# A graph layer on one core: 26 batches of dense edges and 208 gathered groups in place of 23 and 231, and units before products within a step

## The chip, the core and the metric

The kernel runs on one core of a Trainium2 chip. Its engines work side by side and are tied together by semaphores: TensorE (PE) multiplies matrices into PSUM, VectorE (DVE) and ScalarE (ACT) work elementwise, GpSimd (POOL) issues the indirect DMAs that gather rows, SyncE (SP) issues the other DMAs. The metric is the device time of one execution in microseconds, lower is better.

## The reference

A graph of 6250 nodes with 128 features and 206,250 directed edges of three types, sorted by destination. `h` is the layer-normed input after a relu. Each edge sends `relu(W_e[type] h[src] + b_e[type])`, summed by destination and type; each node then applies the matrix of its own type.

```python
h = jnp.maximum(_layernorm(x, axis=-1), 0.0)
src = node_feature[edge_src]                       # node_feature is h
parts = [jax.nn.relu(node_feature)]
for t in range(n_types):                           # 3
    msg = jax.nn.relu(src @ W_e[t].T + b_e[t])
    msg = jnp.where((edge_type == t)[:, None], msg, 0)
    parts.append(jax.ops.segment_sum(msg, edge_dst, num_segments=N))
agg = jnp.concatenate(parts, axis=1)
for t in range(n_types):
    o = agg @ W_n[t].T + b_n[t]
    updated = jnp.where((node_type == t)[:, None], o, updated)
return x + updated + node_feature
```

## The kernel before, in words

*Start.* The nodes are 49 blocks of 128. Each block is normed, turned by PE and multiplied with the three edge matrices; the result, the message of each node for each type, goes to a table in HBM (`message_table`). Beside this DVE computes, from the edge lists, indices, keys and window positions.

Since a message depends only on source and type, the sum over edges is a sum over table rows. The kernel makes it in two ways. The edges are sorted by destination; the first E0 = E - NW x 1920 go the gathered way, the last NW x 1920 the dense way. BATCHES is 23, BW = 2 windows to a batch, so NW = 46.

*Gathered groups.* A group is 512 edges: four indirect DMAs by POOL (L647) bring 128 table rows each into one of six slots of `rows`; DVE makes a one-hot of destinations (`hot`, L1205); PE multiplies (`gathered`, L763, matmuls of L770, 8 instructions in f32); DVE adds the 3 x 20 columns into `acc` at a place read from a register (`add`, L1299, L1297). There are GD = NS = 231 groups.

*Dense windows.* A window is 1920 edges (15 tiles of 128) whose destinations lie in 64 columns. For one type, PE counts how often each of the 6272 sources occurs for each of the 64 destinations, by multiplying one-hots of the low and high part of the source number (`count`, L780, matmuls of L791). The window is counted in three units (`UNITS`), which fill two, two and three PSUM banks (`CUT` says at which of the 64 columns a bank ends). The one-hots of a unit are DVE's (`dense_hot`, L1208, instructions of L1216, L1225, L1230); three sets of buffers, one for each kind of unit, are used again three units later. The banks are three (`psB`): ACT copies each to `counts` in SBUF (`counted`, L949, casts of L957), and PE waits before it fills a bank again (L785). `D_OFF` and `D_WID` say which of the 64 columns each of the 15 tiles may hit; a tile that crosses the end of a bank needs a matmul in each.

*Products.* The counts of a batch (two windows, 128 columns) are multiplied with the message table of that type, which is in SBUF as three bf16 planes (`mem`): 49 matmuls of 384 columns (L807) in seven pieces (`product`, L796). DVE sums the three planes (`dense_sum`, L1318), PE turns the result (`turn_slots`, L812), DVE adds it to `acc` (`dense_add`, L1306). This is done for three types x 23 batches = NQ = 69 numbered q. `counts` has two buffers, by q modulo 2. When the type changes, the planes of the next type come from HBM, where they were prepared on the way (`kept_planes`).

*Blocks.* When all edges of a node block are in `acc`, PE multiplies it with the node matrices (`finish`, L817, 9 matmuls of L825, L826, L829), DVE selects by node type (L1346), SP stores it.

*The order of the work.* Everything after the start is a list of STEPS, which each engine goes through in its own loop. A step has one gathered group, then the block that is due, then the step's pieces. `DENSE` (L109) is the list of all units and pieces: unit k of batch q + 1, piece k of batch q, in turn, with the seventh piece at the end. `dealt` (L125) deals this list over the steps 1 to NS - 7, by sizes (2, 2, 3 for units, 3 for a piece, 9 for a block). PE runs them at L840 to L849, ACT empties the banks in the same order (L1000), and DVE makes the one-hots of step s + 1 in step s, the first before the adds of that step, the others after (L1373 to L1388). A unit of batch q + 1 and a piece of batch q don't depend on each other; the first piece of a batch waits for all its counts (L799), and the counts of batch q + 1 are copied only when the products of q - 1 are done (L952).

Of the kernel before, what the change touches and what calls it, by code (L numbers as in the profile page):

```python
# [24 lines left out]
PAD_SRC = 2666666  # L25
PAD_TYPE = -T * PAD_SRC

BATCHES = 23
BW = 2
WT = 15  # L30
WE = WT * P
LEAD = 2
SLOTS = 6
OFF = (0, 3, 9, 11)
WID = (8, 8, 7, 9)
WS = 9
MID = 9
WG = 20
D_OFF = (0, 4, 9, 13, 17, 21, 25, 29, 33, 37, 40, 44, 48, 51, 55)
D_WID = (9, 9, 7, 7, 7, 7, 6, 6, 6, 7, 8, 7, 8, 9, 9)  # L40
D_WS = 9
D_MID = 27
D_AT = (0, 7, 12)
ROUND = 12582912.0
SL = 64
CUT = (0, 10, 20, 29, 39, 48, 56, 64)
UNITS = ((0, 1), (2, 3), (4, 5, 6))
OWN = ((0, 1, 2, 3), (5, 6, 7, 8), (10, 11, 12, 13, 14))
CROSS = (4, 9)
BG = BW * len(UNITS)  # L50
# [6 lines left out]
MC = 7  # L57
# [5 lines left out]
def build(nc, x, src, dst, etype, ntype, w_e, b_e, w_n, b_n, out):  # L63
# [9 lines left out]
    TD = T * D  # L73
    NW = BATCHES * BW
    E0 = E - NW * WE
    LR = LEAD + NW
    GD = -(-E0 // GE)
    NS = GD
    SF = E0 // GE
    SR = E0 - SF * GE  # L80
    PIECES = len(CUT) - 1
    NQ = T * BATCHES
    NA = LEFT + NB * P + SL
# [8 lines left out]
    assert D == P and NR and ER and GF == G - 1 and NB == MC * 7 and NB == HB  # L92
    assert SF == GD - 1 and SR and LR <= HALF and LR % 16 == 0 and BW * SL <= 128 and max(D_WID) == D_WS and WT % 2 == 1
    assert HB * max(z - a for a, z in zip(CUT, CUT[1:])) <= 512 and CUT[-1] == SL
    assert 5 * EW <= T * NA and EW % 4 == 0 and OFF[-1] + WS == WG and D_OFF[-1] + D_WS == SL and T * JT < 2048
    assert LEFT >= D_MID and SLOPE * G * 1.0 <= N and P < GD <= 2 * P
# [10 lines left out]
    def group_at(s):  # L107
        return NS - 1 - s
# [16 lines left out]
    def dealt(finishing):  # L125
        steps = range(D0, D1 + 1)
        left = sum(size(piece) for piece in DENSE[EARLY:])
        share = (left + SIZE["finish"] * sum(finishing.count(s) for s in steps)) / len(steps)
        hand, at, room = {}, EARLY, 0.0
        for s in steps:  # L130
            room += share - SIZE["finish"] * finishing.count(s)
            z = at
            while z < len(DENSE) and (room >= size(DENSE[z]) / 2 or s == D1):
                room -= size(DENSE[z])
                z += 1
            hand[s], at = DENSE[at:z], z
        return hand


    def touches(g, i):  # L140
        return SLOPE * g - SLACK - MID <= (i + 1) * P - 1 and SLOPE * g + AHEAD + WG > i * P

    def wide_touches(w, i):
        first = SLOPE / TPG * (E0 // P + w * WT)
        return first - SLACK - D_MID <= (i + 1) * P - 1 and first + AHEAD + SL > i * P


    def plan(hand):
        at = {i: s for s in range(D0, D1 + 1) for kind, i in hand[s] if kind == "prod"}
        last = [at[q * MC + MC - 1] for q in range(NQ)]  # L150
        wide_done = [last[NQ - BATCHES + w // BW] + 2 for w in range(NW)]
        ready = [max([s for s in range(NS) if touches(group_at(s), i)] + [wide_done[w] for w in range(NW) if wide_touches(w, i)])
                 for i in range(NB)]
        order = sorted(range(NB), key=lambda i: (ready[i], i))
        fin = []
        for i in order:
            apart = 1 if fin and fin[-1] > last[NQ - 2] + 2 else 2
            after = 0 if ready[i] > D1 else 1
            fin.append(max(ready[i] + after, fin[-1] + apart if fin else 0))
        return at, last, ready, order, fin  # L160

    HAND = dealt([])
    for _ in range(6):
        HAND = dealt([f + 1 for f in plan(HAND)[4]])
    PROD_STEP, LAST, READY, ORDER, FIN = plan(HAND)

    def pieces(s):
        return HAND.get(s, [])

    LATE = [j for j in range(NB) if FIN[j] > LAST[NQ - 2] + 2]  # L170
    SECOND = LATE[1::2]
# [27 lines left out]
        return [j for j in range(NB) if FIN[j] == s]  # L199


    SPLIT = (-1, -1, -1, 0, 0, 0, 2)

    def splits_at(s):
        return [m for m in range(MC) if SPLIT[m] == s]


    def kept_step(k):
        t, c = divmod(k, MC)
        a, z = (PROD_STEP[t * BATCHES * MC] if t else SPLIT[-1]) + 5, PROD_STEP[((t + 1) * BATCHES - 2) * MC]  # L210
        return a + (z - 6 - a) * c // (MC - 1)

    KEEP = [kept_step(k) for k in range((T - 1) * MC)]
    FETCH = [PROD_STEP[((k // MC + 1) * BATCHES - 1) * MC + k % MC] for k in range((T - 1) * MC)]

# [6 lines left out]
    with ExitStack() as ctx:  # L222
        def sb(name, shape, dt=F32):
            return ctx.enter_context(nc.sbuf_tensor(name, shape, dt))
# [18 lines left out]
        def far(a):  # L243
            return a[:, ES:EW]
# [10 lines left out]
        KEPT = [u for own in OWN for u in own]  # L255
        JW = HB * sum(D_WID[u] for u in KEPT)
        JAT = {u: HB * sum(D_WID[v] for v in KEPT if v < u) for u in KEPT}
        JB = max(AB, NB * D)
# [6 lines left out]
        lhot = sb("lhot", [P, len(KEPT), P], BF16)  # L265
        jmid = {u: sb(f"jmid{u}", [P, 2, HB * D_WID[u]], BF16) for u in CROSS}
        lmid = {u: sb(f"lmid{u}", [P, 2, P], BF16) for u in CROSS}
# [15 lines left out]
        col_s = sb("col_s", [1, -(-GD // 4) * 4], I32)  # L283
        col_d = sb("col_d", [1, BATCHES, 4], I32)
        flag = sb("flag", [1, 4], I32)
# [175 lines left out]
        def wide_keys(to, m):  # L461
            n = 2 * TPG
            b = (m - PAIR) // 2
            return (to[:, :, b * n:(b + 1) * n].rearrange("p w (c h) -> p c h w", h=2),
                    psE[m % 2][:, :].rearrange("p (c h w) -> p c h w", h=2, w=HALF)[:, :, :, LEAD:LR])

        def bank_of(i, p):
            return i // 3 * PIECES + p
# [8 lines left out]
        def _(sp):  # L477
# [20 lines left out]
            def dense_tiles(e0):  # L498
                return e0[E0 - LEAD * WE:E].rearrange("(w u j) -> w u j", u=WT, j=P)

# [104 lines left out]
        def _(pool):  # L605
# [10 lines left out]
                      allow_small_or_imprecise_dtypes=True).then_inc(consts, 1)  # L616
            pool.iota(bound[:, SB_:GB], [[0, 1]], base=E0 // P - LEAD * WT, channel_multiplier=WT,
                      allow_small_or_imprecise_dtypes=True).then_inc(consts, 1)
# [8 lines left out]
            for h in range(2):  # L627
                pool.memset(far(e_typ)[h * HALF:h * HALF + LEAD, :], PAD_TYPE).then_inc(lead_ok, 1)
                pool.wait_ge(lead_ok, h + 1)
# [43 lines left out]
        def _(pe):  # L673
# [101 lines left out]
            def hots(i, u):  # L775
                if u in CROSS:
                    return lmid[u][:, i // 3 % 2, :], jmid[u][:, i // 3 % 2, :]
                return lhot[:, KEPT.index(u), :], jhot[:, JAT[u]:JAT[u] + HB * D_WID[u]]

            def count(i):  # L780
                pe.wait_ge(dhot_ok, i + 1)
                for p in UNITS[i % 3]:
                    m = bank_of(i, p)
                    if m >= 3:
                        pe.wait_ge(d_count, m - 2)  # L785
                    low, high = CUT[p], CUT[p + 1]
                    tiles = [u for u in range(WT) if D_OFF[u] < high and D_OFF[u] + D_WID[u] > low]
                    for u in tiles:
                        a, z = max(D_OFF[u], low), min(D_OFF[u] + D_WID[u], high)
                        rows_hot, cols_hot = hots(i, u)  # L790
                        t = pe.matmul(psB[m % 3][:, HB * (a - low):HB * (z - low)], rows_hot,  # L791
                                      cols_hot[:, HB * (a - D_OFF[u]):HB * (z - D_OFF[u])],
                                      start=(u == tiles[0]), stop=(u == tiles[-1]), skip_group_check=True)
# [41 lines left out]
            for s in range(STEPS):  # L835
                if s < NS:
                    gathered(s)
                for j in fin_at(s - 1):
                    finish(j)
                for kind, i in pieces(s)[:1]:  # L840
                    if kind == "build":
                        count(i)
                    else:
                        product(i)
                for kind, i in pieces(s)[1:]:
                    if kind == "build":
                        count(i)
                    else:
                        product(i)  # L849
                for q in turns_of(s):  # L850
                    turn_slots(q)
# [26 lines left out]
        def _(act):  # L878
# [70 lines left out]
            def counted(i):  # L949
# [3 lines left out]
                for p in UNITS[i % 3]:  # L953
                    m, n = bank_of(i, p), CUT[p + 1] - CUT[p]
                    a = k // 3 * SL + CUT[p]
                    act.wait_ge(d_build, m + 1)
# [86 lines left out]
        def _(dve):  # L1043
# [14 lines left out]
            for h in range(2):  # L1058
                for n in range(WC):
                    u = min(2 * n + h, WT - 1)  # L1060
                    dve.memset(off_v[h * HALF:(h + 1) * HALF, n:n + 1], float(D_OFF[u]))
                    m = dve.memset(wid_v[h * HALF:(h + 1) * HALF, n:n + 1], float(D_WID[u]))
# [175 lines left out]
            def take_low():  # L1238
                dve.wait_ge(turn_t, LOW + 1)
                got = psE[LOW % 2]  # L1240
                dve.tensor_scalar(col_s[:, 0:GD], got[0:1, 0:GD], float(LEFT), None, ALU.add)
                dve.tensor_scalar(col_d[:, :, 0:BW], got[0:1, SB_ * P + LEAD:SB_ * P + LR].rearrange("p (b k) -> p b k", k=BW),
                                  float(LEFT), None, ALU.add).then_inc(turn_d, 1)
# [224 lines left out]
```

## Time and profile before

| | us |
|---|---|
| timed, median of 3 | 1320.35 |
| timed, lowest and highest | 1319.23, 1321.12 |
| span of the profiled execution | 1595.0 |
| PE busy in it | 1392.9 |
| DVE busy in it | 1114.8 |
| POOL busy in it | 920.6 |
| ACT busy in it | 584.8 |

No time of its own is given for the profiled execution beside its span. The span is 274.65 us above the median of the timed runs, so durations of single instructions are to be read from it, and sums of idle time with care. In the rows, "issue" and "remote" stand for waits that the profile can't name.

### The profile page before, as it was taken

How to read it: one execution, taken by the hardware profiler on the slowest of the kernel's cores; microseconds unless marked ns; L12 is line 12 of the kernel's file. 1: busy time of each engine (PE TensorE's matmuls, PEld its weight loads, DVE VectorE, ACT ScalarE, POOL GpSimd, SP SyncE). 2: the span in 40 equal slices, each digit the busy share in tenths (PEclk: the TensorE clock that was granted, in tenths of full speed). 3: DMA queues.
4: the chain of work that ended last, by engine and by line, in shares of the span. 5: the costliest groups of instructions: out<-in, count | busy, mean ns of one | idle time of the engine just before them, and what ended most of it. 6: DMA issues, size and time to landing. Idle time of an engine off the chain costs nothing.

```text
span 1595.0 us, 26681 instructions
## 1 busy us (share of the span) xinstructions
PE 1392.9 (87%) x9175; PEld 946.5 (59%) x9175; DVE 1114.8 (70%) x3845; ACT 584.8 (37%) x1165; POOL 920.6 (58%) x979
## 2 busy tenths in 40 slices
PE   7867998998999988898989888988797898888898
PEld 3544665666666656566666566656565565655565
DVE  8786887777878786777777676865565566555542
ACT  6753443433443433343334333432232223222220
POOL 3376666665666665655665565665555565555552
PEclk9978999998999999999999899999998899888989
DMA  9652222122222531222222223321211121111211
GB/s 283 215 136 54 74 72 78 49 74 72 77 50 61 170 88 47 76 60 57 76 79 58 54 65 110 101 54 50 55 45 50 50 52 49 50 47 49 54 46 37
DMA packets 97259, 120.60 MB, mean 76 GB/s; under 512 B 19947, under 2 KB 77170, under 8 KB 97124
## 3 DMA queue, kind: packets, MB, share of 16 engines
q0 software_dynamic: 29568, 60.61, 15.2%
q1 hardware_dynamic: 67078, 58.03, 11.8%
q8 instruction: 75, 1.23, 0.3%
q14 instruction: 60, 0.49, 0.1%
q10 hardware_dynamic: 478, 0.23, 0.0%
HBM read 93.12 MB, written 25.68 MB: 74 GB/s over the span
## 4 chain that ended last, share of the span: by engine, by line
PE 78%; another core or an unknown queue 6%; issue 6%; DVE 6%; ACT 3%; SPq 1%; DMA 0%; DVEq 0%; ACTq 0%
PE ps L807 33%; PE ps L791 23%; PE ps L770 12%; PE ps L829 6%; ACT arena L957 2%; PE ps L826 2%; DVE arena L1216 1%; DVE lhot L1230 1%; PE ps L707 1%; PE ps L814 1%; PE ps L825 1%; DMA acc<-in_dst_dram 0%; DVE work L1323 0%; DVE stats L1088 0%
## 5 line engine op out<-in xcount | busy, mean ns | idle before, releaser
L647 POOL DMA_INDIRECT rows<-message_table,idx x924 | 893.9, 967 | 601.8 <-PE ps L770 239.9
L957 ACT CAST arena<-ps 128x490 f16<-128x490 f32 (+2 forms) x966 | 495.5, 566 | 924.3 <-PE ps L791 585.0
L807 PE MATMUL ps<-mem,arena 128*128 128x384 bf16 x3381 | 659.1, 339 | 12.7 <-DVE mem L1328 6.4
L1216 DVE TENSOR_SCALAR arena<-iota_j,jkey 128x441 bf16<-128x441 f16 (+3 forms) x1794 | 465.8, 324 | 182.8 <-PE ps L791 113.8
L791 PE MATMUL ps<-arena,lhot 128*128 128x294 bf16 (+8 forms) x2622 | 398.2, 284 | 155.4 <-ACT arena L957 78.8
L807 PEld LDWEIGHTS ps<-mem,arena 128*128 128x128 f16 x3381 | 333.6, 103 | 225.8 <-issue 48.0
L791 PEld LDWEIGHTS ps<-arena,lhot 128*128 128x128 bf16 x2622 | 218.8, 102 | 270.7 <-issue 137.8
L1230 DVE TENSOR_TENSOR lhot<-ps,lkey 128x512 bf16<-128x512 f32 (+1 forms) x412 | 297.2, 721 | 0.0
L1297 DVE TENSOR_TENSOR acc<-ps,acc 128x60 f32 (+1 forms) x369 | 80.3, 218 | 267.7 <-PE ps L770 138.0
L770 PEld LDWEIGHTS ps<-onehot,rows 128*128 128x128 f32 x1848 | 250.1, 205 | 18.0 <-issue 8.1
L770 PE MATMUL ps<-onehot,rows 128*128 128x27 f32 x1848 | 244.1, 274 | 4.6 <-DVE acc L1297 4.0
L791 PE MATMUL ps<-jmid,lmid 128*128 128x147 bf16 (+3 forms) x552 | 134.9, 245 | 8.2 <-issue 5.1
L829 PE MATMUL ps<-wnT,acc 128*128 128x384 f32 x294 | 112.3, 521 | 0.4 <-issue 0.2
L829 PEld LDWEIGHTS ps<-wnT,acc 128*128 128x128 f32 x294 | 60.6, 206 | 46.6 <-issue 10.8
L1216 DVE TENSOR_SCALAR jmid<-iota_j,jkey 128x343 bf16<-128x343 f16 x276 | 85.1, 308 | 0.0
L791 PEld LDWEIGHTS ps<-jmid,lmid 128*128 128x128 bf16 x552 | 61.1, 111 | 34.7 <-issue 7.9
L1225 DVE TENSOR_TENSOR lmid<-ps,lkey 128x128 bf16<-128x128 f32 x274 | 76.4, 279 | 0.0
L1205 DVE TENSOR_TENSOR onehot<-ps,key 128x108 f32<-128x108 f32 x231 | 59.2, 256 | 0.0
L1346 DVE SCALAR_TENSOR_TENSOR xr<-ps,mask,xr 128x128 f32<-128x128 f32 x147 | 51.0, 347 | 4.8 <-PE ps L829 1.4
L826 PE MATMUL ps<-wnT,work 128*128 128x384 f32 x98 | 43.7, 528 | 0.4 <-issue 0.4
L707 PE MATMUL ps<-weT,work 128*128 128x384 f32 x96 | 39.5, 493 | 3.4 <-ACT work L906 3.4
L1318 DVE TENSOR_REDUCE slots<-ps 128x128 f32<-128x384 f32 x69 | 37.6, 545 | 0.0
(129 smaller groups left out, 412.6 us busy)
## 6 DMA issues: line engine op xcount, KB each, us to landing
rows<-message_table,idx POOLq DMA_INDIRECT x924
work<-message_table SPq DMA_DIRECT2D x21, 448.0 KB
kept_planes<-work SPq DMA_DIRECT2D x14, 672.0 KB
mem<-kept_planes SPq DMA_DIRECT2D x14, 672.0 KB
message_table<-work SPq DMA_DIRECT2D x25, 192.0 KB, 2.1
message_table<-rows SPq DMA_DIRECT2D x24, 192.0 KB, 2.0
own_hT<-work SPq DMA_DIRECT2D x49, 64.0 KB, 1.8
work<-own_hT SPq DMA_DIRECT2D x49, 64.0 KB
```

Of the source, the lines that this page charges most:

```text
L647: pool.indirect_dma_start(out=rows[:, s % SLOTS, u, :], out_offset=None, in_=table_rows, in_offset=bass.IndirectOffsetOnAxis(ap=idx[:, gro ...
L770: m = pe.matmul(to[:, :, OFF[u]:OFF[u] + WS], rows[:, s % SLOTS, u, :], onehot[:, s % 4, u, :].rearrange("p (t w) -> p t w", t=T), start=( ...
L791: t = pe.matmul(psB[m % 3][:, HB * (a - low):HB * (z - low)], rows_hot, cols_hot[:, HB * (a - D_OFF[u]):HB * (z - D_OFF[u])], start=(u == ...
L807: m = pe.matmul(psQ[q % 2][0:BW * SL, 0:3 * D], counts[q % 2][:, c * MC + e, :], planes[:, c * MC + e, :, :].rearrange("p v d -> p (v d)") ...
L826: pe.matmul(to[:, 0:TD], hT_own[:, j % 4, :], wnT[:, 0, :], start=False, stop=False)
L829: m = pe.matmul(to[:, 0:TD], nodes[:, t, i * P:(i + 1) * P], wnT[:, 1 + t, :], start=False, stop=(t == T - 1))
L957: act.copy(counts[q % 2][:, :, a:a + n], psB[m % 3][:, 0:HB * n].rearrange("p (w h) -> p h w", w=n)).then_inc(d_count, 1)
L1205: dve.tensor_tensor(onehot[:, s % 4, :, :], iota_b, key[:, group_at(s), :].unsqueeze(2).to_broadcast(shape), ALU.is_equal).then_inc(hot_ok, 1)
L1216: dve.tensor_scalar(to, iota_j[:, 0:HB * D_WID[u]], float(t * JT), jkey[:, w, u:u + 1], ALU.add, ALU.is_equal)
L1225: dve.tensor_tensor(lmid[u][:, i // 3 % 2, :], numbers, lkey[:, w, u:u + 1].to_broadcast([P, P]), ALU.is_equal)
L1230: dve.tensor_tensor(lhot[:, at:at + n, :], numbers.unsqueeze(1).to_broadcast(full), lkey[:, w, u:u + n].unsqueeze(2).to_broadcast(full), A ...
L1297: dve.tensor_tensor(there, sums_, there, ALU.add).then_inc(acc_add, 1)
```

## The change

Constants: 26 batches in place of 23. NW is then 52, the edges of the gathered way are 106,410, in 208 groups. `LEAD`, the rows that are loaded ahead of the windows so that their number is a multiple of 16, is 12. Three tiles have other columns, and one bank ends a column earlier. `pieces(s)` gives a step's list in another order: a unit of batch q + 1 is put ahead of the pieces of batch q that stand directly before it in the step. The seventh row of planes is split a step earlier.

```diff
-BATCHES = 23
+BATCHES = 26
-LEAD = 2
+LEAD = 12
-D_OFF = (0, 4, 9, 13, 17, 21, 25, 29, 33, 37, 40, 44, 48, 51, 55)
-D_WID = (9, 9, 7, 7, 7, 7, 6, 6, 6, 7, 8, 7, 8, 9, 9)
+D_OFF = (0, 4, 9, 13, 17, 21, 25, 29, 33, 36, 40, 44, 47, 51, 55)
+D_WID = (9, 9, 7, 7, 7, 7, 6, 6, 6, 8, 8, 7, 9, 9, 9)
-CUT = (0, 10, 20, 29, 39, 48, 56, 64)
+CUT = (0, 10, 20, 29, 39, 47, 56, 64)
     def pieces(s):
-        return HAND.get(s, [])
+        out = []
+        for kind, i in HAND.get(s, []):
+            z = len(out)
+            while kind == "build" and z and out[z - 1][0] == "prod" and out[z - 1][1] // MC == i // BG - 1:
+                z -= 1
+            out.insert(z, (kind, i))
+        return out
-    SPLIT = (-1, -1, -1, 0, 0, 0, 2)
+    SPLIT = (-1, -1, -1, 0, 0, 0, 1)
```

## Rows read from the trace of the kernel before

**Rows 1.** The page: busy us (share of the span) and instructions of each engine.
```profile
PE 1392.9 (87%) x9175; PEld 946.5 (59%) x9175; DVE 1114.8 (70%) x3845; ACT 584.8 (37%) x1165; POOL 920.6 (58%) x979
```
**Rows 2.** The cores: span and mean granted TensorE clock.
```profile
core 0: 1595.0 us, clock 0.927
```
**Rows 3.** The page: the chain that ended last, by engine.
```profile
PE 78%; another core or an unknown queue 6%; issue 6%; DVE 6%; ACT 3%; SPq 1%; DMA 0%; DVEq 0%; ACTq 0%
```
**Rows 4.** Waits: who, for whom, us in total, times, longest us.
```profile
ACT arena L957 <- PE ps L791: 585.0, 336, 9.9
...
POOL rows L647 <- PE ps L770: 239.9, 95, 7.7
...
PE ps L791 <- ACT arena L957: 79.3, 31, 6.4
...
PEld ps L791 <- DVE lhot L1230: 5.0, 5, 2.8
```
**Rows 5.** Windows: us, busy (count) of PE, PEld, DVE, ACT, POOL, clock, DMA, GB/s.
```profile
150.00:200.00 50.00, 46.22 (x347) 31.35 (x345) 41.77 (x142) 22.90 (x45) 31.75 (x33) 1.00 0.25 67
```
**Rows 6.** Timeline of PE, 213 to 227 us: start, us, what, count [idle before].
```profile
213.22 0.25 PE L791 MATMUL ps<-jmid,lmid 128*128 128x196 bf16 x1
...
213.88 1.30 PE L807 MATMUL ps<-mem,arena 128*128 128x384 bf16 x7
215.02 0.97 PE L770 MATMUL ps<-onehot,rows 128*128 128x27 f32 x8
215.83 0.27 PE L791 MATMUL ps<-jmid,lmid 128*128 128x245 bf16 x1
...
216.80 2.44 PE L807 MATMUL ps<-mem,arena 128*128 128x384 bf16 x14
219.07 0.84 PE L791 MATMUL ps<-arena,lhot 128*128 128x441 bf16 x6
...
219.82 1.02 PE L770 MATMUL ps<-onehot,rows 128*128 128x27 f32 x8
...
226.22 0.27 PE L814 MATMUL ps<-ident,slots 128*128 128x128 f32 x1
226.33 0.97 PE L770 MATMUL ps<-onehot,rows 128*128 128x27 f32 x8
```
**Rows 7.** Timeline of PE about one finished block, 1393 to 1397 us.
```profile
1393.85 0.32 PE L825 MATMUL ps<-bn_all,ones 128*128 128x384 bf16 x1
...
1396.59 0.27 PE L791 MATMUL ps<-jmid,lmid 128*128 128x245 bf16 x1
```
**Rows 8.** Timeline at the start of the dense work, 78 us.
```profile
77.98 0.84 PE L791 MATMUL ps<-arena,lhot 128*128 128x441 bf16 x6 [2.26 <-DVEq L1286]
...
78.30 1.10 POOL L647 DMA_INDIRECT rows<-message_table,idx  x1 [6.56 <-DMA message_table<-work]
...
78.51 2.25 ACT L957 CAST arena<-ps 128x490 f16<-128x490 f32 x4 [2.56 <-PE ps L791]
```
**Rows 9.** Timeline at the end.
```profile
1591.92 1.12 DVE L1346 SCALAR_TENSOR_TENSOR xr<-ps,mask,xr 128x128 f32<-128x128 f32 x3 [1.38 <-PE ps L829]
```
**Rows 10.** Timeline of a pause at 181 us: three engines start again.
```profile
180.80 2.34 ACT L957 CAST arena<-ps 128x441 f16<-128x441 f32 x5 [2.51 <-PE ps L791]
...
180.99 0.94 POOL L647 DMA_INDIRECT rows<-message_table,idx  x1 [1.38 <-remote]
...
181.46 0.96 PE L791 MATMUL ps<-arena,lhot 128*128 128x147 bf16 x6 [0.90 <-issue]
```
**Rows 11.** Timeline of POOL: two gathers of one group.
```profile
218.91 0.95 POOL L647 DMA_INDIRECT rows<-message_table,idx  x1 [0.30 <-issue]
...
220.16 0.94 POOL L647 DMA_INDIRECT rows<-message_table,idx  x1 [0.30 <-issue]
```
**Rows 12.** Timeline of DVE: the one-hots of one unit, then an add.
```profile
221.99 1.14 DVE L1216 TENSOR_SCALAR arena<-iota_j,jkey 128x441 bf16<-128x441 f16 x4 [0.62 <-remote]
...
224.06 0.21 DVE L1297 TENSOR_TENSOR acc<-ps,acc 128x60 f32 x1
```

## The prediction

> **What bounds the kernel now.** I read five views, in this order. First the page's busy shares [rows 1] and the cores' clock [rows 2]: PE is busy for 87% of the profiled span, VectorE (DVE) 70%, GpSimd (POOL) 58%, ScalarE (ACT) 37%. The reader should also see what does not fit: PE is busy for 1392.9 us, and the timed runs take 1320.35 us in all. So the profiled execution (span 1595.0 us) is not the timed one with a little more around it; it is stretched by 274.65 us, and its mean granted clock is 0.927. Third, the chain of waits [rows 3]: four fifths of what ended last is PE, in the products (L807), the counts (L791) and the gathered groups (L770). Then the table of waits [rows 4]: POOL, ACT and DVE wait for PE for hundreds of microseconds, PE waits 79.3 us for ACT and about 5 us for DVE. No row has PE waiting for gathered rows to land.
>
> Last, the timeline, for what PE's work costs when nothing is in its way. In the stretch of [rows 5] the granted clock is 1.00, the upper of the two levels (2.4 GHz), and [rows 6] gives start to start: a gathered group 0.81 us (215.02 to 215.83); a one-hot unit of the first kind 0.75 (219.07 to 219.82), the second 0.66 (213.22 to 213.88), the third 0.97 (215.83 to 216.80); a product piece 1.135 (two in 2.27 from 216.80); the turn of a batch's sums 0.11 (226.22 to 226.33). A finished node block is 2.74 [rows 7].
>
> A batch of dense edges of one type is six units (two windows), seven pieces and one turn: 2 x 2.38 + 7 x 1.135 + 0.11 = 12.815 us. Before there are 3 x 23 = 69, with 231 groups and 49 blocks: 69 x 12.815 + 231 x 0.81 + 49 x 2.74 = 884.2 + 187.1 + 134.3 = 1205.6 us. The first count starts at 78.0 [rows 8], and 3 us follow PE's last matmul [rows 9]. 78 + 1205.6 + 3 is 1287 of 1320.35 us. **So in the timed runs PE has at most 33 us without work after the start**, though in the profiled one it has about 308 (1595 - 1287) of idle time and half clock. [Rows 10] shows where much of that comes from: ACT, having waited 2.51 us, and POOL, having waited 1.38 us, are released within 0.2 us of each other, and PE, held by a bank that ACT had not emptied, starts again at 181.46. Time of that kind can't be in the timed runs at more than 33 us. The sum therefore goes on the median: the profile's durations of work are kept, its pauses are not.
>
> **The change, part by part.** *Groups.* 206,250 edges less 52 x 1920 leave 106,410, or 208 groups: 23 fewer. PE: -23 x 0.81 = -18.6 us. POOL: -92 gathers of 1.25 us start to start [rows 11] = -115 us. POOL begins at 78.3 [rows 8] and needs 231 x 5.0 = 1155 us, so it could end at 1233, 87 us before the end: it is not the bound and its saving is worth nothing. DVE loses 23 one-hots and 23 adds, hidden too.
>
> *Batches.* 78 in place of 69. The shifted windows (widths sum to 114, not 112) add 49 columns to units two and three, and one more matmul: 98 columns at the pieces' pace (1.135/7 = 0.162 us for 384) are 0.04 us a window, taken as 0.045 with the extra instruction. A batch is 12.905 us. PE: 78 x 12.905 - 69 x 12.815 = 1006.6 - 884.2 = +122.4 us. All of it is on the path, because PE is. DVE: a unit takes at most 2.07 us [rows 12], so 54 more units are +112 us; its total of units is 468 x 2.07 = 969 us, and with the groups, sums, blocks and planes around 1150. Against PE's 1309 it fits beside it. Kept planes, mask, blocks, final six steps: same count, nothing. The edge load grows from 48 to 64 rows of windows and loses 23 rows of groups, in a start that begins its counts at 78 anyway: 0, between -1 and +3 us.
>
> Net: -18.6 + 122.4 = **+103.8 us**.
>
> *Order within a step.* Working the planner's rule through for 26 batches gives 2.6 units and 3.1 pieces in a step without a block (before 2.15 and 2.5), 1.1 and 1.3 in the 44 with one. Before, every run of counts is a single unit (408 runs of 1), with a piece between. After, there are 83 runs of three units, 63 of two, 63 of one and 6 of four. A unit fills two or three PSUM banks; there are three, and ACT has to empty each. In the old order a piece of 1.135 us covers that. In a run of three, seven banks are filled at 2.43/7 = 0.35 us each and emptied at 0.47 (five in 2.34 us, [rows 10]). First cast 0.53 us after the unit's start [rows 8]; a bank is filled again 0.66 after its cast started (180.80 to 181.46, [rows 10]). So casts start at 0.53, 1.00, 1.47, 1.94; the fourth to seventh bank start at 1.19, 1.66, 2.13 and 2.60, not at 1.09, 1.43, 1.74, 2.17; the last takes 0.25. The run ends at 2.85, not 2.43: 0.42 us lost. Runs of two (four or five banks) lose about 0.2, runs of four 0.8: 83 x 0.42 + 63 x 0.2 + 6 x 0.8 = **+52 us**. No row of before shows a steady run of three, so bounds: below, -8 us (the waits of PE and its weight loads for DVE in [rows 4], if products at the end of a step give DVE time); above, all 156 windows paced by ACT alone, 156 x (7 x 0.47 - 2.43) = +134 us. I take 52, as the rows price each bank. The price could also be smaller where PE already waits: at the start, where DVE's one-hots and planes are late in either order.
>
> DVE in the new order: it may make a unit three ahead once that one's banks are counted, so it works through the products. A heavy step is 2.43 + 0.42 + 3.1 x 1.135 + 0.81 = 7.2 us of PE, and three units are 6.2 us of DVE plus about 0.5 for group and sums: it keeps up, with 0.5 us to spare.
>
> Total: 1320.35 + 103.8 + 52 = **1476 us**.
>
> On the path of gathers, the trace has 0.94 to 1.05 us per gather while DVE is 80% busy. The Trainium skill (SBUF — State Buffer, "SBUF: two separate sides") says that some DVE instructions lock a port that GpSimd needs to write descriptors, and that the gather then waits for DVE. With nine more batches of DVE work that would speak against the change; the even spacing of [rows 11] shows no such wait, and by the rule POOL would be the bound of rival B.
>
> **Rivals.** *A: the order costs nothing* (ACT's real turn is quicker, or PE's 33 idle us take it up): 1320.35 + 103.8 = 1424. For it: ACT is only 37% busy. Against: 0.47 us a bank is in the rows.
>
> *B: POOL paces the groups in the timed runs*, at (1320 - 78 - 10)/231 = 5.33 us a group, not 5.0. Then PE's 33 us are slack that the change eats before it costs: 78 + 1309.4 + 10 to 15 = 1400, with the order's stalls up to 1450. For it: 5.0 is close to 5.33, and POOL's gaps. Against: no wait of PE for rows.
>
> *C: the new short waits lower the clock.* Granted clock stayed 1.00 in [rows 5] although PE paused for 0.90 us there [rows 10], but over the whole profile it was 0.927 [rows 2]. At 0.927 the 1309 us become 1412: 1476 + 103 = 1579; half of it 1525. The Trainium skill (TensorE: Matmul & The Clock Gate, "A second HAM failure mode: psum-queue depth-cycling") says just that: a PE that idles shortly between groups while cycling through PSUM banks swings between the two clock levels. By it C would be the likeliest; the 1.00 in rows 5 speaks against it.
>
> *D, the other side: steps, not work, set the time.* Each step has one exchange POOL, PE, DVE. If a step costs a fixed 1242/233 = 5.3 us whatever is in it, 23 fewer steps give 1320 - 122 = 1198. It decides from where PE's work per step is below that pace; after the change it is 1309/210 = 6.2 us, so the floor is 78 + 1309 = 1387. It wins only if PE's columns ran faster than 2.4 GHz allows, or the timed runs did not do the work. *E: the reorder changes nothing*, because units and products of different batches may not pass each other: counted above, it moves most; 0.00.
>
> **How the numbers follow.** Forecast 0.60 (its own range 1445 to 1500), A 0.20, B 0.09, C 0.08, D and an unseen gain 0.03. The range 1405 to 1520 leaves out C's upper half, B's lowest part and D. 0.2% is 2.6 us, about what the three runs can tell. Faster 0.02, same 0.01, slower 0.97.
>
> **What would show it.** Counts in threes in PE's timeline with gaps of 0.1 to 0.2 us before the fourth to seventh bank, ended by ACT; pieces in threes with no gap; POOL's busy time some 90 us lower (92 gathers of 0.97) and its waits for PE longer; batch cost 12.9 us at clock 1.00. Wrong: no gaps in runs of three (A), PE waiting for rows or DVE (B, or DVE's bursts), clock row lower than before (C), or any time under 1387.

## The result and the profile after

The changed kernel takes 1504.81 us (median of 4 runs, 1504.53 to 1509.37), the kernel before 1320.73 (4 runs): 1.140 times as long, 95% interval 1.1385 to 1.1418. The forecast was 1476, its range 1405 to 1520.

This profile is not stretched: its span is 1503.2 us and its execution took 1504.97. The profile of before on which the prediction rests had a span of 1595.0, so I had the same kernel profiled once more (experiment 6 below; called "before, again"). That one has a span of 1321.0 at a time of 1322.75, and it is what the rest is compared with.

The page of the changed kernel: busy us (share of the span) and instructions of each engine; it answers to [rows 1].

```profile
PE 1439.8 (96%) x10011; PEld 959.6 (64%) x10011; DVE 1217.5 (81%) x4186; ACT 631.2 (42%) x1291; POOL 847.2 (56%) x887
```

The page of before, again:

```profile
PE 1286.0 (97%) x9175; PEld 910.4 (69%) x9175; DVE 1107.7 (84%) x3845; ACT 572.9 (43%) x1165; POOL 935.0 (71%) x979
```

PE is busy for 97% of a span that is the timed one. Windows of before, again (columns as in [rows 5]) show where the rest is: before 150 us, where the granted clock is 0.80, that is, at the lower of its two levels for part of the stretch.

```profile
80.00:150.00 70.00, 56.14 (x378) 38.61 (x376) 64.75 (x192) 40.75 (x69) 54.76 (x51) 0.80 0.40 106
150.00:1300.00 1150.00, 1147.36 (x8459) 824.06 (x8457) 975.70 (x3394) 478.21 (x939) 853.11 (x874) 1.00 0.29 81
```

and of the changed kernel:

```profile
80.00:150.00 70.00, 52.31 (x344) 34.84 (x345) 62.04 (x187) 39.53 (x67) 53.16 (x49) 0.78 0.39 107
150.00:1300.00 1150.00, 1125.47 (x8101) 756.83 (x8099) 961.24 (x3295) 478.27 (x950) 660.91 (x674) 0.99 0.24 67
```

The reader should not take the difference of the busy shares (1147 and 1125 of 1150) for the loss: the ends of matmuls are modelled, a row ends some 0.15 us after the next could begin, and a wait shorter than that shows as busy. The instruction counts do better: 8459 against 8101 in the same 1150 us, at nearly the same clock.

So I cut PE's time from start to start. For each shape of matmul the lower fifth of its start-to-start times is its clean duration; what a start comes later than that is a loss. Sums over the trace, in us:

| | before, again | changed | difference |
|---|---|---|---|
| start, to the first count | 79.3 | 81.7 | +2.4 |
| PE's work at clean durations | 1217.9 | 1320.8 | +102.8 |
| lost before 150 us | 23.1 | 26.7 | +3.6 |
| lost after 150 us | -3.2 | 70.2 | +73.4 |
| after PE's last start | 3.7 | 3.7 | 0 |
| span | 1321.0 | 1503.2 | +182.2 |

(The -3.2 says how exact the method is.) After 150 us the changed kernel has 378 losses between 0.06 and 0.8 us, 58.0 us in all, and 8 longer ones, 18.0 us in all (shorter ones and the method's error make up -5.8). The old kernel has 12 and 2, of 3.4 and 2.1 us. A loss is not all waiting: where the clock is lower, the slower matmuls count as a loss too. Of the 23.1 us before 150 us in the kernel before, a granted clock of 0.80 over 70 us can make up to 14.

The table of waits of the changed kernel (who, for whom, us in total, times, longest) answers to [rows 4]:

```profile
ACT arena L963 <- PE ps L797: 743.4, 221, 9.6
POOL rows L653 <- PE ps L776: 382.5, 195, 6.5
...
PEld ps L797 <- ACT arena L963: 62.4, 182, 4.8
...
ACT work L984 <- DVE work L1339: 45.0, 14, 5.1
PE ps L797 <- ACT arena L963: 30.3, 56, 4.3
```

and of before, again:

```profile
ACT arena L957 <- PE ps L791: 654.5, 395, 6.3
...
POOL rows L647 <- PE ps L770: 57.2, 99, 1.3
```

PE's weight loads now wait for ACT's casts 182 times. ACT at the same time stands idle for PE in 221 long stretches where it had 395 shorter ones: its work has become bursts. POOL, with 92 gathers less in a longer run, waits 382.5 us for slots.

The small losses, in one run of three units of the changed kernel (timeline of PE, its weight loads and ACT, 519 to 522 us):

```profile
518.91 0.84 PE L797 MATMUL ps<-arena,lhot 128*128 128x441 bf16 x6
...
519.45 3.39 ACT L963 CAST arena<-ps 128x490 f16<-128x490 f32 x7 [1.63 <-PE ps L797]
...
520.07 0.16 PEld L797 LDWEIGHTS ps<-arena,lhot 128*128 128x128 bf16 x3 [0.23 <-ACT arena L963]
...
521.03 0.65 PEld L797 LDWEIGHTS ps<-arena,lhot 128*128 128x128 bf16 x7 [0.20 <-ACT arena L963]
...
521.83 0.97 PE L813 MATMUL ps<-mem,arena 128*128 128x384 bf16 x5
```

The first cast starts 0.54 us after the unit, seven casts take 3.39 us end to end, and the products begin at 521.83: 2.92 us for three units whose clean time is 2.43. The losses are 0.2 us each, one for a bank.

The long losses look different (same kernel, 363 to 368 us):

```profile
363.69 0.84 PE L797 MATMUL ps<-arena,lhot 128*128 128x441 bf16 x6
...
365.01 1.07 DVE L1339 TENSOR_TENSOR work<-work 128x896 f32<-128x896 f32 x1
365.48 2.06 POOL L653 DMA_INDIRECT rows<-message_table,idx  x1 [0.30 <-issue]
...
366.12 0.94 ACT L984 CAST work<-work 128x896 bf16<-128x896 f32 x1 [4.62 <-DVE work L1339]
...
366.96 3.38 ACT L963 CAST arena<-ps 128x490 f16<-128x490 f32 x7
...
367.58 0.47 PE L797 MATMUL ps<-arena,lhot 128*128 128x98 bf16 x3 [2.67 <-ACT arena L963]
```

PE has filled three banks by 364.9. ACT empties none: it stands at the second cast of a kept plane (L984; a piece of the next type's planes, prepared on the way), which waits for DVE's subtraction (L1339), which DVE's program has at the end of a step, behind the one-hots of the next one's units. ACT had been idle for 4.62 us; then it does that cast, then the banks, and PE has lost 2.67 us. Seven of the eight long losses end 1.5 to 1.6 us after such a cast began.

### The profile page after: what moved, and what is told of

Same layout as the page of the kernel before. It is cut to its first block, busy times and chain, and to the rows that moved or that the text cites. A ratio compares the mean times of both kernels' runs of the same rounds, so it can differ in the third digit from the quotient of the medians.

```text
span 1503.2 us, 28779 instructions
## 1 busy us (share of the span) xinstructions
PE 1439.8 (96%) x10011; PEld 959.6 (64%) x10011; DVE 1217.5 (81%) x4186; ACT 631.2 (42%) x1291; POOL 847.2 (56%) x887
## 4 chain that ended last, share of the span: by engine, by line
PE 86%; DVE 6%; ACT 5%; issue 1%; DMA 1%; POOL 0%; SPq 0%; DVEq 0%; ACTq 0%; POOLq 0%
PE ps L813 40%; PE ps L797 24%; PE ps L776 10%; PE ps L835 6%; ACT arena L963 4%; DVE arena L1222 2%; PE ps L832 2%; DVE lhot L1236 1%; DMA own_hT<-work 1%; PE ps L713 1%; DVE work L1339 1%; PE ps L820 1%; PE ps L831 1%; ACT work L984 1%; DVE work L1329 0%
## 5 line engine op out<-in xcount | busy, mean ns | idle before, releaser
L653 POOL DMA_INDIRECT rows<-message_table,idx x832 | 820.5, 986 | 584.1 <-PE ps L776 382.5
L963 ACT CAST arena<-ps 128x490 f16<-128x490 f32 (+2 forms) x1092 | 541.4, 601 | 746.9 <-PE ps L797 743.4
L1222 DVE TENSOR_SCALAR arena<-iota_j,jkey 128x441 bf16<-128x441 f16 (+3 forms) x2028 | 526.4, 323 | 157.8 <-PE ps L797 157.7
L813 PEld LDWEIGHTS ps<-mem,arena 128*128 128x128 f16 x3822 | 371.2, 99 | 231.8 <-issue 4.9
L797 PE MATMUL ps<-arena,lhot 128*128 128x294 bf16 (+8 forms) x3120 | 446.1, 272 | 32.8 <-ACT arena L963 30.3
L1236 DVE TENSOR_TENSOR lhot<-ps,lkey 128x512 bf16<-128x512 f32 (+1 forms) x466 | 335.6, 720 | 0.0
L776 PEld LDWEIGHTS ps<-onehot,rows 128*128 128x128 f32 x1664 | 210.0, 193 | 14.6 <-issue 4.0
L776 PE MATMUL ps<-onehot,rows 128*128 128x27 f32 x1664 | 204.2, 263 | 3.9 <-DVE acc L1303 3.9
L797 PE MATMUL ps<-jmid,lmid 128*128 128x147 bf16 x624 | 129.9, 245 | 7.2 <-DVE lhot L1236 6.5
L835 PE MATMUL ps<-wnT,acc 128*128 128x384 f32 x294 | 102.8, 486 | 0.0
L1222 DVE TENSOR_SCALAR jmid<-iota_j,jkey 128x343 bf16<-128x343 f16 (+1 forms) x312 | 96.2, 308 | 0.0
```

What stands on the lines that cost most here:

```text
L653: pool.indirect_dma_start(out=rows[:, s % SLOTS, u, :], out_offset=None, in_=table_rows, in_offset=bass.IndirectOffsetOnAxis(ap=idx[:, gro ...
L776: m = pe.matmul(to[:, :, OFF[u]:OFF[u] + WS], rows[:, s % SLOTS, u, :], onehot[:, s % 4, u, :].rearrange("p (t w) -> p t w", t=T), start=( ...
L813: m = pe.matmul(psQ[q % 2][0:BW * SL, 0:3 * D], counts[q % 2][:, c * MC + e, :], planes[:, c * MC + e, :, :].rearrange("p v d -> p (v d)") ...
L835: m = pe.matmul(to[:, 0:TD], nodes[:, t, i * P:(i + 1) * P], wnT[:, 1 + t, :], start=False, stop=(t == T - 1))
L963: act.copy(counts[q % 2][:, :, a:a + n], psB[m % 3][:, 0:HB * n].rearrange("p (w h) -> p h w", w=n)).then_inc(d_count, 1)
L1222: dve.tensor_scalar(to, iota_j[:, 0:HB * D_WID[u]], float(t * JT), jkey[:, w, u:u + 1], ALU.add, ALU.is_equal)
```

## The experiments

Each was timed beside the kernel before, on the same chip, whose medians there were 1322.57 (experiments 1 to 4), 1320.97 (5, 7, 8) and 1321.83 (9, 10).

**1. The batches alone.** The changed kernel with the old order. The split of the seventh row goes back with it; no run has that alone.

```diff
     def pieces(s):
-        out = [] ... (units ahead of pieces)
+        return HAND.get(s, [])
-    SPLIT = (-1, -1, -1, 0, 0, 0, 1)
+    SPLIT = (-1, -1, -1, 0, 0, 0, 2)
```

> 26 batches and 208 groups with the old order of pieces (units and pieces in turn) and the planes split as before. Theory 1 (the two parts add; PE is full, the work costs +104 us and the order is an extra): 1320.7 + 104 = 1425 us, between 1415 and 1432, and PE without waits for ACT after the start. Rival A' (the order costs nothing, the work costs all of the 184 us, by waits for DVE or ACT that more units bring): about 1500 us. Rival B (PE had 33 us of slack that the work fills first): 1392 to 1410 us.

Measured 1441.57 us, ratio 1.0903 (1.0881 to 1.0925), +119 us. Its trace gives 1319.8 us of clean work, the first count at 81.6, 26.8 lost before 150 us and 7.1 after. PE's waits for ACT are 9.7 us in 9 waits (30.3 in 56 in the changed kernel). The time is 10 us above the expected bounds: the work was right to 1 us, but the expectation had left out the later start (2.3), the losses before 150 us (3.7) and five waits behind kept planes, which grow with the load even in the old order (7.1 against -3.2). Both rivals are out: the time is far from 1500, and PE had no 33 us of slack for the work to fill.

**2. The order alone.** The kernel before with the new `pieces(s)`.

```diff
 BATCHES = 23
     def pieces(s):
-        return HAND.get(s, [])
+        out = [] ... (units ahead of pieces)
```

> 23 batches and 231 groups as before, with the new order within a step. 62 runs of three units and 86 of two arise, where the changed kernel has 83, 63 and 6 of four. Theory 1 (each bank beyond the third in a run waits for ACT): 62 x 0.42 + 86 x 0.2 = +43 us by the prediction's price, up to +60 by what the changed kernel's trace shows: 1364 to 1380 us. Rival (the order only hurts when DVE is as full as with 26 batches): 1320 to 1335 us. Rival (the order gives DVE time): under 1318 us.

Measured 1377.40 us, ratio 1.0417 (1.0399 to 1.0434), +55 us, inside the expected range. Clean work is that of before (1219.4); 45.1 us are lost after 150 us, 46.1 of them in 259 losses under 0.8 us and 7.3 in five longer (the method's error is below zero, as above). The order costs the same kind of time where DVE is less loaded. The parts nearly add: 119 + 55 = 174 of 184 us. The remaining 10 are about what the longer runs of 26 batches cost. Counted in PE's matmuls of the traces, the changed kernel has 89 runs of three units, 58 of two and 79 of one, and this one 43, 103 and 73. (The counts in the prediction and in the expectations of experiments 2 and 7 came from the planner's rule and don't fit: no run has four units.) So 439 banks are filled again within a run (the fourth and every later one of it) in place of 333. The small losses differ by 58.0 - 46.1 = 11.9 us; 106 banks at the 0.132 us of experiment 7 would be 14.

**3. Casts of half a bank.** The first test of what the runs of units wait for. From the third batch on, the kernel leaves out the casts of the other half of each bank's columns.

```diff
+                    n = n // 2 if q >= 2 else n
                     act.copy(counts[q % 2][:, :, a:a + n], ...
```

> The changed kernel, but from the third batch on ACT copies only the first half of each bank's columns, so the counts of the other half are old ones; all else is done in full. A cast should then take about 0.3 us in place of 0.57. Theory 1 (ACT's emptying of the banks is what the runs of units wait for): nearly all of the waits go, 1430 to 1450 us. Rival T3 (the units wait for DVE's one-hots, which come in bursts): within 10 us of the changed kernel's 1504.8.

Measured 1470.18 us, 34.6 less than the changed kernel: neither theory's number. The timeline of ACT in it says why theory 1 was off by half:

```profile
504.54 2.64 ACT L964 CAST arena<-ps 128x245 f16<-128x245 f32 x7 [1.87 <-PE ps L797]
```

Seven casts of half the columns take 2.64 us, not 7 x 0.3: 0.38 us each (0.48 before, 3.39/7), still a little above PE's own 0.35 us a bank. Small losses fell from 58.0 to 23.0 us, 378 to 113. The long ones stayed (21.2 us in 11), and the wait of the kept plane's cast (L985 in this run) for DVE was still there, 51.3 us in 14. That was the hint that two mechanisms were at work.

**5. The kept plane's cast later.** The test of the second.

```diff
                 if s > 0:
                     for m in splits_at(s - 1):
                         plane_mid(m)
-                for k in keeps_at(s - 1):
-                    kept_mid(k)
                 for k in keeps_at(s):
                     kept_top(k)
                 for kind, i in pieces(s):
                     if kind == "build":
                         counted(i)
+                for k in keeps_at(s - 1):
+                    kept_mid(k)
```

> The changed kernel, with ACT's second cast of a kept plane (L984, waits for DVE's L1339) put behind the casts of the step's banks; nothing is left out. In the changed kernel's trace 7 of the 8 waits of PE over 0.8 us after 150 us (17 us in all) end about 1.5 us after such a cast has begun. Theory 1b (with the units first, PE needs ACT at the start of a step, just where ACT stands waiting for DVE): 1504.8 - 15 to 18 = 1487 to 1490 us. Rival (those waits come from DVE's burst and only coincide): 1500 us or more.

Measured 1484.25 us, 20.6 less (expected 15 to 18). The long losses fell from 8 to 1 (18.0 to 1.1 us), the small ones stayed (55.1 us in 343). The granted clock is part of the gain (see rival C below). Two lines moved in ACT's program give back a ninth of the change's cost.

**7. At most two units in a run.**

```diff
-            while kind == "build" and z and ... == i // BG - 1:
+            while (kind == "build" and z and ... == i // BG - 1
+                   and [o[0] for o in out[:z - 1][-2:]] != ["build", "build"]):
```

> The changed kernel with at most two units put together: 146 runs of two and 6 of three in place of 83 of three, 63 of two and 6 of four. Banks that have to be filled again within a run fall from 456 to 233. Theory 1 (0.13 us for each such bank, 58 us / 456 in the changed kernel's trace): 28 us less, and a few us of the kept casts: 1470 to 1478 us. Rival (a price for each run, however long, as DVE is late once for each): 152 runs in place of 152, unchanged, 1500 us or more.

Measured 1478.80 us, 26.0 less (expected 26 to 34). The trace has 147 runs of two units and none longer, where the changed kernel has 147 of two or three; 216 banks are filled again within a run, 223 fewer, as the expectation had it. Small losses are 34.1 us in 207. So the price is for each bank that must be emptied within a run, not for each run: 58.0 / 439 = 0.132 us in the changed kernel, 34.1 / 216 = 0.158 here, 46.1 / 333 = 0.138 in experiment 2, but for each run of two or more 0.39, 0.23 and 0.32. Taken by the kind of run, after 150 us and without the runs that hold a long loss, the three traces agree: a run of two units with four banks loses 0.15 us in all three, one with five banks 0.29, 0.30 and 0.34, and one of three units 0.51 (0.49 in experiment 2).

**9. Both taken away.** Experiments 3 and 5 together.

> The changed kernel with both suspected costs of the order reduced at once: from the third batch on ACT copies only the first half of each bank's columns (the counts of the other half are old ones), and the kept plane's second cast stands behind the banks' casts. Theory 1 (the two are separate and both ACT's): 1504.8 - 34.6 (half casts alone) - 20.6 (later kept cast alone) = 1450 us, within 10 us of the 1441.6 of the old order. Rival (one wait counted twice): 1464 to 1470 us, as with half casts alone.

Measured 1447.73 us, as the sum of the two parts says (1450), 6 us above the old order's 1441.57. (The old order was not run with half casts; it has 7.1 us left to lose after 150 us.) Long losses 6.8 us, small ones 13.7. The two mechanisms are separate, and together they are the price of the order. The largest of PE's waits for a count is now DVE's (for ACT it is 4.7 us in two):

```profile
PE ps L797 <- DVE lhot L1237: 11.7, 10, 3.4
```

**6. The kernel before, again.** No edit.

> The kernel before, once more, for a profile that isn't stretched (the first has 1595 us of span for 1320). Theory 1: first count at 78 us, PE's work about 1219 us start to start at its clean durations, and 15 to 25 us without work, nearly all of it before 150 us. Rival B (POOL paces it): PE waits for rows to land, over 20 us in all.

Span 1321.0 us; first count at 79.3, clean work 1217.9, 20.0 us lost (23.1 before 150 us and, by the method's error, -3.2 after). PE waits for landed rows in no row of the table of waits. This settles what the stretched profile had left to an argument.

**4, 8. Fewer batches.** The kernel before with 22 batches (`LEAD = 4`, 238 groups) and with 21 (`LEAD = 6`, 246 groups), old order.

```diff
-BATCHES = 23
+BATCHES = 22        # and 21
-LEAD = 2
+LEAD = 4            # and 6
```

> The kernel before with 22 batches and 238 groups (four lead rows in place of two), old order. Theory 1 (PE is full, POOL not): 3 batches less at 12.815 us and 7 groups more at 0.81 us: 1320.7 - 38.4 + 5.7 = 1288 us; POOL needs 78 + 238 x 5.0 + 12 = 1280 us and is close behind. Rival B (POOL paces the kernel before): 7 groups more at 5.0 to 5.3 us: 1355 to 1358 us.

> The kernel before with 21 batches and 246 groups (six lead rows), old order. With 22 batches PE waited for rows to land (36 us of the waits), so POOL has taken over. Theory 1: POOL sets the time: 80 + 246 x 5.0 + 12 = 1322 us, up to 1335 with its pauses. Rival (the gain from batches goes on): 1310.7 - 25.6 + 0.81 = 1286 us.

22 batches take 1310.66 us, ratio 0.9908 (0.9892 to 0.9925), a gain of 12 us where 33 were forecast; 21 take 1349.38, ratio 1.0219 (1.0202 to 1.0236). Waits with 21:

```profile
PE ps L770 <- DMA rows<-message_table,idx: 56.5, 70, 2.7
```

and the group of gathers, busy and idle, with 22 (there PE waits 12.5 us for rows):

```profile
L647 POOL DMA_INDIRECT rows<-message_table,idx x952 | 931.9, 979 | 296.3 <-issue 285.8 <-DMA message_table<-work 6.5 <-PE ps L770 4.0
```

With 22 batches POOL waits for PE only 4.0 us (1.5 with 21): it issues almost without a break, at (931.9 + 296.3)/952 = 1.29 us a gather, 5.16 a group. The last gather ends at 1302 us of 1311. So POOL becomes the bound between 23 and 22 batches, and 21 follow it: eight groups more are 41 us, the measured step is 39.

**10. A version meant to beat both.** 22 batches, kept cast later, two tiles a column narrower.

```diff
-D_WID = (9, 9, 7, 7, 7, 7, 6, 6, 6, 7, 8, 7, 8, 9, 9)
+D_WID = (9, 9, 7, 7, 7, 7, 6, 6, 6, 6, 8, 7, 7, 9, 9)
```

> A version meant to beat both: 22 batches, 238 groups, old order, the kept plane's second cast behind the banks' casts, and two tiles a column narrower (2 x 49 columns less in each window). With 22 batches PE has 1186 us of work and POOL 80 + 238 x 5.05 = 1282 us for the gathers. Theory 1 (POOL and PE now share the bound): the narrower tiles are 132 x 0.04 = 5 us of PE, of which half counts: 1306 to 1311 us, ratio 0.988 to 0.993. Rival (PE alone is the bound with 22 batches): 1310.7 - 5 - 2 = 1303 us or less.

Measured 1316.64 us, ratio 0.9960 (0.9947 to 0.9973). It beats the kernel before by 0.4%, not the plain 22 batches. Its clean work did fall, from 1186.0 to 1180.9 us, and PE's losses rose from 41.4 to 49.1: PE's time was not what counted any more. The forecast of 1306 to 1311 was too low. It is slower than plain 22 batches by 6 us (the two were not timed together). In the two profiled executions, 1317.06 and 1313.4 us, the last gather ends at 1305.9 and 1302.2, so the 3.7 us between them are there already at POOL's end: it begins 0.9 us later, and its 951 steps from gather to gather take the rest. Why they do stays open.

## Why the prediction held, and where it fell short

*What bounds the kernel.* Right. PE loses only 20 us after the start, up to 14 of them to the lower clock before 150 us. The argument, that durations of a stretched profile are good and its idle time is not, gave "at most 33 us without work". The sum behind it, 1205.6 us of work, was 12 short of the clean 1217.9; that falls out of the difference.

*The work.* Right: +103.8 forecast, +102.8 measured. The pieces are those of [rows 6], at the upper level of the clock, times the counts.

*POOL is not the bound.* Right for both kernels, with a wrong margin. I took 5.0 us a group from the spacing of two gathers [rows 11]; the mean is 5.16 when POOL hardly waits (experiment 4). At that pace it would end at 79.7 + 231 x 5.16 = 1272, not at 1233, which is why 22 batches gained 12 us and not 33. The even spacing of two gathers also hid what the prediction set aside. In before, again, the median gather takes 0.946 us, but 31 of the 924 take more than 1.15 us, the longest 2.758. Of these 31, 28 run beside one of DVE's 42 subtractions of 128x896; the 59 gathers beside one take 1.29 us in the mean, the others 0.96. The gather of 2.06 us at 365.48 above is such a case. So on the gathers' side the traces do show longer times beside some of DVE's instructions; that DVE is the cause is not shown, as no run takes the subtractions away. This did not matter for the change.

*The edge load at nothing, between -1 and +3.* The first count is 2.4 us later. In the other traces it comes at 78.0 to 79.3 us with 23 batches and at 79.9 to 83.9 with 26.

*The order, +52.* The mechanism was right, the term too small: 1504.8 - 1441.6 = 63 us on top of the batches. The step that fell short is the price of a run, 0.42 us for three units and 0.2 for two, which counted ACT as free to empty banks whenever PE had filled them. The small losses are 58 us against 52, and two errors partly cancel in that, by luck. The runs were miscounted: 89 of three and 58 of two at the prediction's own prices are 49 us. And the prices were up to 20% low: a run of three lost 0.51 us (in the timeline above, 2.92 us in place of 2.43, where 2.85 was worked out). Missing altogether was ACT's own queue: behind L984 a bank waits for DVE, and the new order puts PE's need for ACT right there; ACT stood there up to 5.1 us and PE lost up to 3.4. 20.6 us go with it (experiment 5). The sum had a term for the waits that the change adds and none for a wait that was already there and comes to lie in front of one.

*DVE keeps up.* Right to within some 10 us; PE's waits for one-hots are what remains in experiment 9.

*Rivals.* A (order costs nothing, 1424) is ruled out by experiments 1 and 2. B (POOL paces) by before, again. C came true in a small part, which the sum had not priced: the mean granted clock is 0.984 against 0.987. After 150 us it fell to the lower level in four short stretches, at 260, 417, 584 and 642 us, each during or just after a long loss of PE behind L984 (2.1, 2.1, 2.9 and 3.4 us); at the three others (1.8, 2.8 and 1.8 us) it stayed. The window of the changed kernel about the last of the four, and the long window of experiment 5, which has 343 small losses and none behind L984:

```profile
638.00:648.00 10.00, 6.77 (x47) 4.55 (x46) 10.00 (x31) 4.61 (x8) 5.00 (x4) 0.83 0.17 44
```

```profile
150.00:1480.00 1330.00, 1317.16 (x9404) 886.68 (x9401) 1095.79 (x3769) 535.42 (x1068) 768.68 (x784) 1.00 0.24 66
```

Four such windows at 0.83 cost at most 4 x 10 x 0.17 = 7 us, an estimate; they are within the 20.6 us that experiment 5 gives back. The Trainium skill's page TensorE: Matmul & The Clock Gate, "A second HAM failure mode: psum-queue depth-cycling", says that short idle times from cycling PSUM banks make the clock swing. For the small losses, of mean 0.15 us, these traces don't agree: with 343 of them the clock stayed at the upper level. Beside the long waits for a bank it did fall.

D: the floor held, and fewer steps brought nothing.

## What to carry to other kernels

When one engine is full, price a change by its instructions at clean start-to-start times; here that was right to 1 us in 103. Putting like work together takes away the cover under which another engine empties the buffers: count buffers, filling and emptying pace, and then read the other engine's whole queue at that place, because a wait that cost nothing there may now stand in front of the bound. And when a profile's span is far above the timed runs, keep its durations and mistrust its gaps, or take another.

## What the runs showed that I had not expected

The same program had one profile with a span of 1595.0 us and one of 1321.0, where the timed runs don't differ (1320.35 and 1322.75). Start-to-start times of work were the same in both (clean work 1218.6 and 1217.9 us); all of the difference was late releases, as in [rows 10], and a lower clock beside them (0.93 between 150 and 1567 us, against 1.00). What made the releases late stays open.

A cast of half the columns is not half a cast: seven of 196 to 245 columns take 2.64 us in a row, seven of 392 to 490 columns 3.39.

Short waits for a PSUM bank left the clock alone and long ones did not always: with 343 small losses it was granted in full from 150 to 1480 us (experiment 5), while at four of the changed kernel's seven long waits behind L984 it fell to the lower level.
